# Loading the input and storing the output in quarters, and a norm with transposes and an earlier last root, in a twelve-layer decoder kernel

**Profile.** How to read it: one execution, slowest core, us unless ns; L and a number is a source line. 1 busy time by engine, 2 the same in 40 slices (tenths; PEclk the granted TensorE clock), 3 DMA queues, 4 the chain that set the end, 5 groups by cost and what they waited for, 6 DMA issues and landing times. The chain is left out here.

```text
span 3023.8 us, 39613 instructions
## 1 busy us (share of the span) xinstructions
PE 2727.0 (90%) x15416; PEld 1539.2 (51%) x15416; DVE 1790.1 (59%) x2993; ACT 1223.3 (40%) x2546; POOL 1145.4 (38%) x1045
## 2 busy tenths in 40 slices
PE   6999998899979998978788888999989999997899
PEld 3554554556644443546456565566633333334556
DVE  3444435523347771368578777367568887886523
ACT  1343333423216672133355545366534444332422
POOL 2323211365531100052445443099524444451365
PEclk8999998899988999889899999899979999998999
DMA  2000001021110002146212222201000000001032
GB/s 94 1 1 1 1 2 73 1 71 42 56 40 1 1 1 89 41 117 176 72 54 64 74 64 77 76 34 51 6 1 1 1 1 1 1 1 47 3 137 100
DMA packets 33566, 126.47 MB, mean 42 GB/s; under 512 B 8929, under 2 KB 11746, under 8 KB 27202
## 3 DMA queue, kind: packets, MB, share of 16 engines
q1 hardware_dynamic: 31842, 120.79, 12.2%
q0 software_dynamic: 1536, 3.15, 0.5%
HBM read 106.86 MB, written 17.06 MB: 41 GB/s over the span
## 5 line engine op out<-in xcount | busy, mean ns | idle before, releaser
L307 PE MATMUL ps<-parts 128*128 128x512 f32 (+8 forms) x5544 | 1206.3, 433 | 69.3 <-POOL parts L321 15.7
L307 PEld LDWEIGHTS ps<-parts 128*128 128x128 f32 (+3 forms) x5544 | 670.8, 191 | 590.7 <-issue 306.1
L317 ACT ACTIVATE work<-ps 128x512 f32<-128x512 f32 (+5 forms) x954 | 520.0, 571 | 909.9 <-PE ps L307 817.8
L321 POOL TENSOR_TENSOR work<-work 128x512 f32<-128x512 f32 x380 | 504.0, 1337 | 505.6 <-ACT work L317 300.1
L337 DVE TENSOR_REDUCE fw_sb<-ps 128x2 f32<-128x1024 f32 (+3 forms) x384 | 414.5, 1085 | 272.9 <-PE ps L307 272.4
L307 PE MATMUL ps<-work 128*32 128x256 f32 (+5 forms) x2396 | 360.4, 419 | 8.5 <-DVE work L334 4.8
L307 PE MATMUL ps<-work,fw_sb 128*128 128x512 f32 (+1 forms) x720 | 327.2, 553 | 13.8 <-DVE work L321 8.2
L317 ACT ACTIVATE fw_sb<-ps 128x512 f32<-128x512 f32 (+5 forms) x394 | 204.4, 536 | 286.6 <-PE ps L307 244.8
L321 DVE TENSOR_TENSOR work<-work,ps 128x512 f32<-128x512 f32 (+1 forms) x196 | 121.8, 622 | 278.7 <-POOL work L321 273.1
L307 PEld LDWEIGHTS ps<-work 128*32 128x32 f32 (+2 forms) x2396 | 137.6, 136 | 179.4 <-issue 144.4
L311 PE MATMUL ps<-wc_sb,fw_sb 128*128 128x128 f32 x1128 | 203.8, 293 | 12.5 <-DVE fw_sb L334 3.3
(11 more groups left out here) (142 smaller groups left out, 3194.2 us busy)
## 6 DMA issues: line engine op xcount, KB each, us to landing
work<-scr_w SPq DMA_DIRECT2D x29, 1024.0 KB, 4.7
work<-scr_places SPq DMA_DIRECT2D x64, 256.0 KB
work<-scr_sk SPq DMA_DIRECT2D x64, 128.0 KB, 2.6
scr_sp<-wr_sb SPq DMA_DIRECT2D x64, 128.0 KB, 2.2
fw_sb<-in_f SPq DMA_DIRECT2D x1, 6528.0 KB, 19.7
fw_sb<-in_f SPq DMA_DIRECT2D x1, 5376.0 KB, 15.2
fw_sb<-in_f SPq DMA_DIRECT2D x1, 4608.0 KB, 17.6
work<-scr_w SPq DMA_DIRECT2D x8, 512.0 KB, 5.6
```

Of the source, the lines that this page charges most:

```text
L307: return self.e.matmul(o, l, r, start=start, stop=stop) if self.e else Unwritten()
L317: return self.e.activation(o, i, f, bias=bias, scale=scale)
L321: return self.e.tensor_tensor(o, a, b, op) if self.e else Unwritten()
```

**Starting point.**

- Time, median of 3 runs: 3019.29 us (3015.55 to 3019.38)
- Span of the profiled execution (its own time, from its first to its last instruction): 3023.8 us
- PE busy: 2727.0 us, 90% of the span
- DVE busy: 1790.1 us, 59%
- ACT busy: 1223.3 us, 40%
- POOL busy: 1145.4 us, 38%
- Mean granted clock of TensorE: 0.936 of full speed

**Computes.**

```python
def _layernorm(x, axis=-1, eps=1e-05):
    m = jnp.mean(x, axis=axis, keepdims=True)
    v = jnp.var(x, axis=axis, keepdims=True)
    return (x - m) / jnp.sqrt(v + eps)
...
    x = x + _L0_attn_ref(_layernorm(x, axis=-1), ...)
    x = x + _L0_xattn_ref(ctx_1024, _layernorm(x, axis=-1), ...)
    x = x + _L0_ffn_ref(_layernorm(x, axis=-1), ...)
    x = x + _L1_attn_ref(_layernorm(x, axis=-1), ...)
    ...
    x = x + _L3_ffn_ref(_layernorm(x, axis=-1), ...)
    return x
```

**Modification.** Four edits. The loads are cut: the constants needed by the first norm are moved to the front of `wc` and come first by themselves (`HEAD`, 386 columns), then the input in four quarters, then the rest. The first norm waits for the head and, per quarter, for that quarter; what comes after it waits for the rest and for `w0`. The stage `Shared` is gone and its four casts are on POOL in the first norm (`FirstNorm`). `in_nat` is issued ahead of `w1`. In every norm the spread is done by PE transposes in place of matmuls (one instruction each on PE). In `Norm` the last reciprocal stands ahead of the multiplication of quarter 2, and in `RootMean` the multiplications are one quarter later. The output is stored in four quarters, each after its own addition.

```diff
+HEAD = 386
...
+        self.start = Each(self, "start", ("head", 0, 1, 2, 3, "rest"))
...
     def centre_pe(self, e, c):
         k = self.k
+        if self.arrived is not None:
+            e.wait_ge(*self.arrived[c])
...
         for i in range(4):
-            ins = e.matmul(self.spread[c][:, tile(i)], view(self.r[:, 4 * c + i:4 * c + i + 1], [0, 128]), k.cst("id"))
+            ins = e.transpose(self.spread[c][:, tile(i)], view(self.r[:, 4 * c + i:4 * c + i + 1], [0, 128]), k.cst("id"))
...
+        self.root_dve(e, NC - 1)
         self.norm_dve(e, NC - 2)
-        self.root_dve(e, NC - 1)
         self.norm_dve(e, NC - 1)
...
     def dve(self, e):
         for c in range(NC):
             self.root_dve(e, c)
-            if c:
-                self.norm_dve(e, c - 1)
+            if c > 1:
+                self.norm_dve(e, c - 2)
+        self.norm_dve(e, NC - 2)
         self.norm_dve(e, NC - 1)
...
-        self.picks = PickNorm(k, "norm_attn0", [("nat", self.nat)])
+        self.picks = FirstNorm(k, "norm_attn0", [("nat", self.nat)], k.start)
...
+class FirstNorm(PickNorm):
...
+    def pool(self, e):
         k = self.k
+        e.wait_ge(*self.arrived["rest"])
         for o, i in ((k.cmb, k.cm[:, :]), (k.idb, k.cst("id")), (k.trib, k.cst("tri")), (k.oneb, k.cst("ones"))):
-            e.copy(o[:, :], i)
...
+            e.copy(o[:, :], i).then_inc(*k.made_g.up((self.tag, o.name)))
+        super().pool(e)
...
-    parts = [[Shared(k), a0.picks, a0], [Norm(k, "norm_cross0"), Cross(k, "cross0", 0, True)], ffn_stages(k, 0),
+    parts = [[a0.picks, a0], [Norm(k, "norm_cross0"), Cross(k, "cross0", 0, True)], ffn_stages(k, 0),
...
-        e.wait_ge(*start["all"])
+        e.wait_ge(*k.start["head"])
...
-            e.wait_ge(*k.weights[i // 3]["in"])
             for s in part:
                 all_ended(e, done)
+                if done:
+                    e.wait_ge(*k.start["rest"])
+                    e.wait_ge(*k.weights[i // 3]["in"])
                 run(s, e)
...
-        e.dma_start(out, k.xT[:, :]).then_inc(*stored.up("output"))
-        e.wait_ge(*stored["output"])
+        for c in range(NC):
+            e.wait_ge(*k.made_v[parts[-1][-1].tag, "output", c])
+            e.dma_start(out[:, ch(c)], k.xT[:, ch(c)]).then_inc(*stored.up(("output", c)))
+        e.wait_ge(*stored["output", NC - 1])
```

More of the change, by code:

```diff
@@ L62, in layouts @@
     C = Pack()
-    for name, r, c in (("id", 128, 128), ("mean", 128, 128), ("tri", 128, 128), ("ones", 128, 128),
-                       ("hmask", 128, 16), ("vmask", 128, 512), ("corr", 128, 256),
-                       ("lt4", 128, 16), ("lt8", 128, 64), ("centre", 128, 128), ("vm2", 128, 128), ("jmask", 128, 4), ("place", 128, 1), ("either", 128, 2), ("mrow", 128, 1), ("eps5", 128, 1), ("eps6", 128, 1)):
+    for name, r, c in (("id", 128, 128), ("mean", 128, 128), ("centre", 128, 128), ("eps5", 128, 1), ("eps6", 128, 1),
+                       ("tri", 128, 128), ("ones", 128, 128), ("hmask", 128, 16), ("vmask", 128, 512), ("corr", 128, 256),
+                       ("lt4", 128, 16), ("lt8", 128, 64), ("vm2", 128, 128), ("jmask", 128, 4), ("place", 128, 1), ("either", 128, 2),
+                       ("mrow", 128, 1)):
         C.add(name, r, c)
@@ L565, in buffers @@
         ps = self.k.ps
-        self.sq, self.r = sq, r
+        self.sq, self.r, self.arrived = sq, r, None
         self.spread, self.sums = Slots([ps[4], ps[5]]), Slots([ps[6], ps[7]])
@@ L3667, in ffn_stages, with __init__, build @@
     return before + [Experts(k, 3, A, Routing3(k, A, k.lnT), k.lnT, 11, units, range(16, 18), 2, 10, ACT.Silu, True)]
-class Shared(Stage):
-    def __init__(self, k):
-        super().__init__("shared")
-        self.k = k
-    def dve(self, e):
+class FirstNorm(PickNorm):
+    def __init__(self, k, tag, tabs, arrived):
+        super().__init__(k, tag, tabs)
+        self.arrived = arrived
+    def pool(self, e):
         k = self.k
+        e.wait_ge(*self.arrived["rest"])
         for o, i in ((k.cmb, k.cm[:, :]), (k.idb, k.cst("id")), (k.trib, k.cst("tri")), (k.oneb, k.cst("ones"))):
-            e.copy(o[:, :], i)
-def build(nc, ins, out, dbg=None):
+            e.copy(o[:, :], i).then_inc(*k.made_g.up((self.tag, o.name)))
+        super().pool(e)
+def build(nc, ins, out):
     ctx = ExitStack()
@@ L3686, in build @@
     stored = k.event("stored", 16)
-    start = k.event("start", 16)
     k.stages = {}
@@ L3718, in through @@
                 done += 1
-            if dbg is not None:
-                all_ended(e, done)
-                e.wait_ge(*stored["dbg", i])
     def pe(e):
@@ L3735, in sp @@
     def sp(e):
-        e.dma_start(k.xT[:, :], ins["xT"]).then_inc(*start.up("x"))
-        e.dma_start(k.wc[:, :], ins["wc"]).then_inc(*start.up("constants"))
-        e.dma_start(k.cm[:, :], ins["cmask"]).then_inc(*start.up("mask"))
-        e.dma_start(k.ctxT[:, :], ins["ctxT"]).then_inc(*start.up("context"))
-        e.dma_start(k.ctxF[:, :], ins["ctxF"]).then_inc(*start.up("all"))
+        e.dma_start(k.wc[:, 0:HEAD], ins["wc"][:, 0:HEAD]).then_inc(*k.start.up("head"))
+        for c in range(NC):
+            e.dma_start(k.xT[:, ch(c)], ins["xT"][:, ch(c)]).then_inc(*k.start.up(c))
+        rest = k.start.of["rest"]
+        e.dma_start(k.wc[:, HEAD:k.C.n], ins["wc"][:, HEAD:k.C.n]).then_inc(*rest.up("constants"))
+        e.dma_start(k.cm[:, :], ins["cmask"]).then_inc(*rest.up("mask"))
+        e.dma_start(k.ctxT[:, :], ins["ctxT"]).then_inc(*rest.up("context"))
+        e.dma_start(k.ctxF[:, :], ins["ctxF"]).then_inc(*rest.up("rest"))
         load_w(e, 0)
-        load_w(e, 1)
         done = 0
@@ L3748, in sp @@
                 done += 1
+                if done == 1:
+                    load_w(e, 1)
+            if i == len(parts) - 1:
+                break
             all_ended(e, done)
@@ L3755, in sp @@
                 load_f(e, i // 3)
-            if dbg is not None:
-                e.dma_start(dbg[i], k.xT[:, :]).then_inc(*stored.up(("dbg", i)))
-                e.wait_ge(*stored["dbg", i])
-        e.dma_start(out, k.xT[:, :]).then_inc(*stored.up("output"))
-        e.wait_ge(*stored["output"])
+        for c in range(NC):
+            e.wait_ge(*k.made_v[parts[-1][-1].tag, "output", c])
+            e.dma_start(out[:, ch(c)], k.xT[:, ch(c)]).then_inc(*stored.up(("output", c)))
+        e.wait_ge(*stored["output", NC - 1])
     for program in (pe, act, dve, pool, sp):
```

**Predicted.** PE is busy most of the span, but stages don't overlap, so waits at the start, norm tails and store count. 26.5 + 2.3 + 1.5 + 11.3 + 1.0 = 42.6 us off 3019.3 gives 2977; range 2962 to 2990.

**Effect.** Change in run time: -1.3%.

| | before | after |
|---|---|---|
| Time, median | 3018.5 us (5 executions, 3014.37 to 3019.38) | 2982.45 us (5 executions, 2969.67 to 2985.15) |
| Ratio after to before | | 0.9873, 95% interval 0.9846 to 0.9899 |
| Measured again in a later series, beside the last experiments | 3018.83 us (12 executions) | 2976.3 us (6 executions); ratio 0.987, interval 0.983 to 0.9909 |
| Span of the profiled execution | 3023.8 us | 2967.9 us |

The kernel is 36.1 us faster by the first pair of medians and 42.5 by the second. The forecast was 2977, 42.6 less. The profiled execution of the kernel after is the quickest of its five, so its span may not be read as the gain: 3023.8 - 2967.9 is 55.9, and part of that is chance, as will be seen.

The account below looks back on a forecast made before the run.

Parts of the forecast that it names:

- ten ordinary norms: Norms between stages: 0.89 from spreads 0 and 1, 1.26 from the reciprocal, 0.5 from the last spread; 2.65 us each.
- `RootMean`: The thirteenth norm: sixteen of its 32 spread instructions go, saving 0.9 to 2.0 us, taken as 1.5.
- start: Program start to first attention: attention begins at 19.2 us in place of 30.54, after POOL's table cast; gain 11.3.
- end: Final store: the last 256 KB quarter lands sooner than the whole 1024 KB; gain 1.0 us, bounds 0.4 to 1.6.
- 1.26 for the reciprocal: Tail of a norm: the last reciprocal follows the last root by 0.03 us and no longer by 1.29.
- the bytes ahead of it are the same: Start: `w0` lands at 14.5 us as before, then `in_nat` at 17.2, cast by POOL to 19.1.
- The rival of a table sharing with `w1`: Start: `in_nat` and `w1` share transfer engines, both land at 21.2, attention starts at 23.2; 2981 us, chance 0.03.
- The wait for the table: Start: `in_nat` lands at 17.2, POOL casts it for 1.89 us, and the attention starts at 19.2.
- if the last finds an empty queue: Final store: the upper bound of the gain, 1.6 us, when the last quarter has no other transfer ahead.
- The clock: Whole program: net effect of the granted clock put at zero, bound 11 us either way.
- Clock lost for good: Rival: transposes don't count as PE activity, all norms run at half clock, 96 us more; 3073 us, chance 0.03.
- Transposes no cheaper: Rival in the norms: each transpose takes two paces, so only the early reciprocal remains; 2995 us, chance 0.04.

Follow-up runs that it names:

- first profile: The kernel after, unchanged, in its first profiled execution, the quickest of its five: span 2967.9 us.
- second profile: The kernel after, unchanged, profiled again with the later series: span 2975.4 us.
- the two kernels above: The kernel after with 256 unread PE transposes, or 128 unread f32 matmuls, added ahead of two norms; 0.108 us a transpose after the start, 0.11 for the matmuls.

**Why the prediction was right, and where its sizes were off.**

The terms, in us saved, worked out of the traces as differences of the stages' lengths (from the end of one stage's last drain to the next's):

| term | forecast | first profile | second profile |
|---|---|---|---|
| ten ordinary norms | 26.5 | 26.6 | 28.2 |
| norm ahead of the second attention | 2.3 | 2.6 | 2.4 |
| `RootMean` | 1.5 | 0.8 | 0.5 |
| start | 11.3 | 9.2 | 9.7 |
| end | 1.0 | 1.5 | 1.5 |
| sum | 42.6 | 40.7 | 42.3 |
| stages that the change doesn't touch | 0 | 15.2 | 6.1 |
| of these, the first attention | 0 | -2.0 | -4.3 |

- *The norms* were right in size and in their pieces, and the experiments take them apart. One piece was right only for this order of argument: 1.26 for the reciprocal belongs to the old norm, in which the multiplication that it passes is late by matmul spreads. As an edit by itself it gave 1.13 there, and beside transposes 0.74.
- *The start* was mis-sized: 9.2 in place of 11.3. The failing step is "the bytes ahead of it are the same", by which `w0` would land at 14.5 and the table at 17.2. The bytes were the same, but with the input cut in quarters `w0` was issued 2.5 us later (1.9 in the second profile) and landed at 16.8; with one input transfer the table itself lands at 16.7. The rival of a table sharing with `w1` had the symptom (the attention late) with a cause that the run without `w1` behind the table does not show at all. The first matmul was at 5.00 (4.0 to 5.2 in the eight profiles with the same first five transfers and nothing ahead of the centring) and not at 3.9, which cost nothing, since in both profiles the norm was over before POOL's cast had ended.
- *The wait for the table* was put at no cost beyond its length, and that failed too. PE idles through it, and in both profiles of the kernel after the attention begins at half clock (1.92 us for two matmuls, 1.04 where the norm is last). In the eight profiles in which PE had idled 2.1 us or more there, the attention took 39.6 to 41.8 us to its next pair of matmuls of this form; in five of the six with at most 1.3 us of idle time, 37.5 to 38.3, and 40.0 in the sixth. At that second pair the kernel after is only 5.6 and 7.2 us ahead of the kernel before. So part of what the start gains is given back in a stage that the change doesn't touch; how much of the 2.0 and 4.3 in the table is chance the runs don't tell.
- *`RootMean`* was mis-sized the same way in both profiles: 0.8 and 0.5, for 1.5. By its instructions the saving was there: with some 10 us of the stage at half clock in both, matmul spreads take 13.2 and transposes 11.0. But the profile of before had less half clock in this stage (0.74 against 0.55), and that took most of it. This was no accident of two profiles: from the first matmul of `RootMean` to its last multiplication the mean granted clock was 0.50 to 0.55 in all ten profiles with transposes, and 0.62 to 0.83 in all four with matmuls. Whether the transposes themselves or the shorter work does it stays open.
- *The end* gave 1.5, near the bound of 1.6 "if the last finds an empty queue". The row now is 2.3 us for 256 KB against 3.9 for the whole. The estimate of 1.8 from the Trainium skill ("DMA: Bandwidth & Descriptors", section "Anatomy of one DMA — SWDGE (gpsimd) path") was nearer to it than the forecast's 1.0, though its figures are for another kind of queue.
- *The clock* was put at no net effect, and the side-by-side series bears this out for the program as a whole: 0.938 with transposes and with matmuls. `RootMean` and the attention's beginning are two places where clock was lost. No norm ran at half clock throughout, and of the eight ordinary norms that had full clock before seven kept it in the first profile and all in the second. *Clock lost for good* rested on transposes not holding the clock. The Trainium skill ("TensorE: Matmul & The Clock Gate", section "Part 4: PE-mode transpose") has it that the full clock does not engage for them; the two kernels above contradict it, with 0.108 us a transpose after a start at 0.21, and 1.00 throughout 28 us of nothing else. *Transposes no cheaper* fell too: four take 0.60 at full clock.
- *The sum* came out at 40.7 and 42.3, and the medians at 36.1 and 42.5. That 42.6 was met so closely is in part luck: in the second profile the start is short by 1.6 and `RootMean` by 1.0, while the norms gave 1.7 more and the end 0.5 more. Most of the norms' extra is that one at full clock gave 2.77 and not 2.65; the rest lies in norms that had half clock. The first profiled execution was quicker than the terms explain by 15.2, in stages that both programs share; 9.3 of it is the stage shown above, which took 178.6 before and 179.8 in the second profile, so at least this much is chance of the execution, not the change.
- *The range*: added straight, the forecast's own bounds give 2964 to 2993 and not 2965 to 2989. Both medians lie inside either way.

**What to carry to other kernels.**

When a wait is shared by two edits, price them in both orders: one alone gave 2.03, the other 1.13, both 2.77. Before cutting a load into pieces so that work can begin sooner, find what ends the wait last; here it was the table's transfer, which the pieces made later, so that the early start paid only in part. Ask also what the stage behind the wait begins with: after an idle PE it began at half clock. Where executions of one kernel differ by more than an edit is worth (38 us in six executions here), read the edit from its own stage in the trace, and compare medians only within one series.

**What was not expected of the hardware.**

- Executions of the same kernel differ with the granted clock: 2967.76 us at 0.943 and 3005.64 at 0.928, about 2.5 us for 0.001. One stage alone differed by 10.5 us between two executions. A single execution cannot tell 20 us.
- How long after the first matmul PE stays at half clock differs from execution to execution: the eight sums some 4 us behind it took 1.10 us in the first profile of the kernel after, 1.97 in the second and in two other kernels with the same instructions. It cost the first norm 2.4 to 2.5 us (14.7 and 14.8 against 12.3), more than starting it 1 us sooner gave.
- Four input transfers of 256 KB took 4.8 us each to land (median; 3.9 in the second profile); one of 1024 KB took 4.7 to 4.8. Cut in quarters or in halves, the input left the transfers behind it later: the last of `w0` and the table came at 18.6 to 19.7 with pieces, and at 16.7 with one transfer (one execution). SP also issued `w0` 1.4 to 2.1 us later with quarters than with one transfer (5.1 to 5.8 and 3.72). By the two windows above the DMA engines had both less to do and a lower rate while busy; how the delay divides between the later issue and the rows of 2 and 4 KB was not settled.
